# Cross-attention on eight cores: value products with the transposed probabilities stationary, normalisation after them

### What does this kernel compute?

```python
normed = x * rsqrt(mean(x**2, -1) + 1e-6) * norm_w
q = split_heads(normed @ wq)                 # 16 heads of 64
k = split_heads(ctx_1024 @ wk)
v = split_heads(ctx_1024 @ wv)
scores = einsum("bhqd,bhkd->bhqk", q, k)
attn = softmax(scores, -1)
ctx = einsum("bhqk,bhkd->bhqd", attn, v)
out = x + merge_heads(ctx) @ wo
```

### What does the change do?

In tiles 0 to 5 the probabilities stay unnormalised when they are transposed. The value product takes the transposed probabilities (128 keys x 128 queries) as the stationary operand and 64 columns of the values as the moving one, so its result has queries on the partitions and the 64 columns of a head side by side. VectorE inverts the sums of two heads at once, multiplies the result by them while it copies it out of PSUM to `ctx_n`, and a new unit of the plan, CX, transposes that tile on TensorE into the layout of before, some units later; ScalarE copies it to `ctx_raw`, and GpSimd splits it as before. Tiles 6 and 7 are as before, but the scores of tile 7 are followed by the CX of tile 5.

```diff
--- before.py
+++ after.py
@@ -121,6 +121,7 @@
         minus_max = sb("minus_max", [P, NH], fp32)
         den = sb("den", [P, NH], fp32)
         rec = sb("rec", [P, NH], fp32)
+        ctx_n = sb("ctx_n", [P, 2, P], fp32)
         ctx_raw = sb("ctx_raw", [P, 2, Q], fp32)
         ctx_hl = sb("ctx_hl", [P, 2, NT, Q], f32r)
         osb = sb("osb", [P, D], fp32)
@@ -202,13 +203,16 @@
                 ("wk", 2), ("Q", 0), *W(0, 6, 7), ("wv", 2), ("wv", 3),
                 *scores(0), *K(2), *V(1, 0, 2),
                 *T(0), *scores(1), *W(2, 0, 1, 2), ("PV", 0),
-                *T(1), *scores(2, *K(3)), ("wk", 3), ("Q", 1), ("PV", 1),
-                *T(2), *scores(3, *K(4)), ("wo", 0), *W(2, 3), ("PV", 2),
-                *T(3), *scores(4, *K(5)), *V(2, 4, 6), ("PV", 3),
-                *T(4), *scores(5, *K(6)), ("wo", 1), *V(3, 4), ("PV", 4),
-                *T(5), *scores(6, *K(7)), *V(3, 6), ("PV", 5),
-                *T(6), *scores(7), ("O",), ("PV", 6), *T(7), ("OM",), ("PV", 7), ("OL",)]
-        UNITS = [u for u in plan if u[0] in ("X", "Q", "K", "V", "W", "T", "PV", "O")]
+                *T(1), *scores(2, *K(3)), ("wk", 3), ("CX", 0), ("Q", 1), ("PV", 1),
+                *T(2), *scores(3, *K(4)), ("CX", 1), ("wo", 0), *W(2, 3), ("PV", 2),
+                *T(3), *scores(4, *K(5)), ("CX", 2), *V(2, 4, 6), ("PV", 3),
+                *T(4), *scores(5, *K(6)), ("CX", 3), ("wo", 1), *V(3, 4), ("PV", 4),
+                *T(5), *scores(6, *K(7)), ("CX", 4), *V(3, 6), ("PV", 5),
+                *T(6), ("S", 7), ("CX", 5), *E(14), *E(15), ("O",), ("PV", 6), *T(7), ("OM",), ("PV", 7), ("OL",)]
+        UNITS = [u for u in plan if u[0] in ("X", "Q", "K", "V", "W", "T", "PV", "CX", "O")]
+
+
+        EARLY = NT - 2
         KEYS = [u for u in UNITS if u[0] == "K"]
 
         LATE_VALUES = [u for u in plan[plan.index(("PV", 0)):] if u[0] in ("V", "W")]
@@ -287,10 +291,10 @@
                 nc.gpsimd.tensor_tensor(dst, raw, hi.bitcast(fp32), ALU.subtract).then_inc(done, 1)
 
 
-            for what, *i in [u for u in plan if u[0] in ("wk", "wv", "wo", "PV")]:
+            for what, *i in [u for u in plan if u[0] in ("wk", "wv", "wo", "CX")]:
                 i = i[0]
-                if what == "PV" and i < NT - 2:
-                    pool.wait_ge(*freed(number("PV", i)))
+                if what == "CX":
+                    pool.wait_ge(*freed(number("CX", i)))
                     nc.gpsimd.tensor_copy(ctx_hl[:, 0, i], ctx_raw[:, i % 2]).then_inc(early_hi, 1)
                     pool.wait_ge(early_hi, i + 1)
                     lo(ctx_hl[:, 1, i], ctx_raw[:, i % 2], ctx_hl[:, 0, i], early_lo)
@@ -383,15 +387,16 @@
                                            ).then_inc(aux_free[BANKS[n]], 1)
                         continue
                     evacuate(n, probs_T[:, j, :, rows(half)], bank(n).rearrange("p (k q) -> p k q", q=DK))
+                elif what == "CX":
+                    t = i[0]
+
+                    if t >= 2:
+                        act.wait_ge(early_lo, t - 1)
+                    evacuate(number("CX", t), ctx_raw[:, t % 2], bank(number("CX", t))[:, 0:Q])
                 elif what == "PV":
                     t = i[0]
                     n = number("PV", t)
-                    if t < NT - 2:
-
-                        if t >= 2:
-                            act.wait_ge(early_lo, t - 1)
-                        evacuate(n, ctx_raw[:, t % 2], bank(n)[:, 0:Q])
-                    else:
+                    if t >= EARLY:
                         act.wait_ge(*ready(n))
                         nc.scalar.copy(ctx_hl[:, 0, t], bank(n)[:, 0:Q]).then_inc(ctx_hi, 1)
 
@@ -414,10 +419,14 @@
                 lo(q_hl[:, 1, tiles], bank(n).rearrange("p (n q) -> p n q", q=Q),
                    q_hl[:, 0, tiles]).then_inc(aux_free[BANKS[n]], 1)
 
+            def invert_sums(t):
+                dve.wait_ge(p_ready, 2 * t + 2)
+                nc.vector.reciprocal(rec[:, 2 * t:2 * t + 2], den[:, 2 * t:2 * t + 2]).then_inc(rec_done, 1)
+
             def normalise(h):
                 dve.wait_ge(p_ready, h + 1)
                 nc.vector.reciprocal(rec[:, h:h + 1], den[:, h:h + 1]).then_inc(rec_done, 1)
-                dve.wait_ge(rec_done, h + 1)
+                dve.wait_ge(rec_done, h - EARLY + 1)
                 nc.vector.tensor_scalar(probs[:, h % 2], probs[:, h % 2], rec[:, h:h + 1], None,
                                         ALU.mult).then_inc(pn_ready, 1)
 
@@ -468,8 +477,21 @@
                         dve.wait_ge(s_ready, h + 1)
                         nc.vector.tensor_reduce(minus_max[:, h:h + 1], S[h % 2].rearrange("p b k -> p (b k)"), AX.X,
                                                 ALU.max, negate=True).then_inc(max_done, 1)
-                elif what == "N":
+                elif what == "N" and i[0] >= 2 * EARLY:
                     normalise(*i)
+                elif what == "N" and i[0] % 2 == 1:
+                    invert_sums(i[0] // 2)
+                elif what == "PV" and i[0] < EARLY:
+                    t = i[0]
+                    n = number("PV", t)
+                    dve.wait_ge(*ready(n))
+                    dve.wait_ge(rec_done, t + 1)
+                    if t >= 2:
+                        dve.wait_ge(*ready(number("CX", t - 2)))
+                    nc.vector.tensor_tensor(ctx_n[:, t % 2].rearrange("p (j d) -> p j d", d=DK),
+                                            bank(n)[:, 0:P].rearrange("p (j d) -> p j d", d=DK),
+                                            rec[:, 2 * t:2 * t + 2, None].to_broadcast([P, 2, DK]),
+                                            ALU.mult).then_inc(aux_free[BANKS[n]], 1)
                 elif what == "T" and i[0] >= NH - 2 and i[1] == 1:
 
                     h, half = i
@@ -605,7 +627,10 @@
                     if half == 0:
 
                         continue
-                    pe.wait_ge(pn_ready, h + 1)
+                    if h < 2 * EARLY:
+                        pe.wait_ge(p_ready, h + 1)
+                    else:
+                        pe.wait_ge(pn_ready, h - 2 * EARLY + 1)
                     for k in range(KT):
                         for q in range(2):
                             last = nc.tensor.transpose(bank(n - 1 + q)[:, DK * k:DK * k + DK],
@@ -617,6 +642,15 @@
                     for unit in UNITS:
                         if unit[0] in ("V", "W") and unit[1] * VW == t * P:
                             pe.wait_ge(*freed(number(*unit)))
+                    if t < EARLY:
+                        for j in range(2):
+                            for half in range(KH):
+                                pe.wait_ge(*freed(number("T", 2 * t + j, half)))
+                            for k in range(KT):
+                                last = mm(bank(n)[:, DK * j:DK * j + DK], probs_T[:, j, k],
+                                          v[:, k, P * t + DK * j:P * t + DK * j + DK], start=(k == 0), stop=(k == KT - 1))
+                        last.then_inc(aux_ready, 1)
+                        continue
                     for k in range(KT):
                         for j in range(2):
                             if 2 * t + j == NH - 1 and k in (part.start for part in LAST_PARTS):
@@ -628,6 +662,9 @@
                             last = mm(bank(n)[rows(j), 0:Q], v[:, k, P * t + DK * j:P * t + DK * j + DK],
                                       probs_T[:, j, k], start=(k == 0), stop=(k == KT - 1))
                     last.then_inc(aux_ready, 1)
+                elif what == "CX":
+                    pe.wait_ge(*freed(number("PV", i[0])))
+                    nc.tensor.transpose(bank(n)[:, 0:Q], ctx_n[:, i[0] % 2], ident[:]).then_inc(aux_ready, 1)
                 elif what == "O":
                     output(range(NT - 2), n).then_inc(aux_ready, 1)
                 elif what == "OM":
```

### What does the profiler show before the change?

The page is one execution under the profiler, slowest core; times in us unless marked ns, Lnnn a source line. Parts: engine busy times, 40 slices in busy tenths (PEclk is TensorE's granted clock), DMA queues, the critical chain, the costliest instruction groups (busy, mean ns, idle before and its releaser), DMA issues.

```text
span 101.4 us, 2266 instructions; the slowest of 8 cores (99.9 to 101.4 us)
## 1 busy us (share of the span) xinstructions
PE 95.3 (94%) x934; PEld 81.9 (81%) x934; DVE 55.3 (55%) x91; ACT 61.8 (61%) x119; POOL 16.2 (16%) x28
## 2 busy tenths in 40 slices
PE   4986999999999999999999999999999999999980
PEld 4975988887798788879978897999798889988860
DVE  0542747020785393089619927990697199368811
ACT  5433972536596686659586955914596866457510
POOL 2000231060800000200620091002004600200000
PEclk9999998889999999999999999999999999999998
DMA  2999999900000000000000000000000000000001
GB/s 67 202 243 268 325 333 313 347 29 0 0 0 0 6 0 0 0 10 0 3 0 0 6 0 0 0 0 6 0 0 0 6 0 0 0 6 0 0 0 52
DMA packets 2025, 5.64 MB, mean 56 GB/s; under 512 B 224, under 2 KB 480, under 8 KB 1888
## 3 DMA queue, kind: packets, MB, share of 16 engines
q1 hardware_dynamic: 2016, 5.51, 17.9%
HBM read 5.37 MB, written 0.13 MB: 54 GB/s over the span
## 4 chain that ended last, share of the span: by engine, by line
PE 87%; DMA 7%; SPq 1%; ACT 1%; issue 1%; DVE 0%
PE ps L503 43%; PE ps L628 15%; PE ps L598 12%; PE ps L611 9%; DMA raw<-stream 7%; PE ps L541 4%; PE ps L517 4%; SPq L267 1%; ACT c_hl L347 1%; DVE osb L489 0%; ACT ctx_hl L396 0%; PE ps L533 0%
## 5 line engine op out<-in xcount | busy, mean ns | idle before, releaser
L469 DVE TENSOR_REDUCE minus_max<-ps 128x1 f32<-128x1024 f32 x16 | 18.8, 1220 | 24.3 <-PE ps L598 24.3
L503 PE MATMUL ps<-wv_hl,c_hl 128*128 128x256 f32 (+1 forms) x144 | 25.2, 327 | 0.5 <-ACT wv_hl L357 0.5
L503 PE MATMUL ps<-c_hl,wk_hl 128*128 128x512 f32 (+1 forms) x108 | 24.5, 375 | 1.0 <-ACT c_hl L347 1.0
L503 PEld LDWEIGHTS ps<-wv_hl,c_hl 128*128 128x128 f32 x144 | 21.5, 193 | 3.3 <-issue 1.0
L331 ACT ACTIVATE probs<-ps,minus_max 128x1024 f32<-128x1024 f32 x16 | 17.9, 1118 | 9.1 <-DVE minus_max L469 9.1
L503 PEld LDWEIGHTS ps<-c_hl,wk_hl 128*128 128x128 f32 x108 | 18.3, 188 | 6.4 <-issue 3.3
L336 ACT COPY probs_T<-ps 128x512 f32<-128x512 f32 x29 | 15.0, 601 | 2.9 <-PE ps L611 2.9
L628 PE MATMUL ps<-probs_T,v 128*64 128x128 f32 x256 | 16.0, 276 | 0.0
L628 PEld LDWEIGHTS ps<-probs_T,v 128*64 128x64 f32 x256 | 14.0, 137 | 1.5 <-issue 0.7
L598 PE MATMUL ps<-k_hl,q_hl 64*128 64x512 f32 x96 | 13.3, 405 | 0.0
L421 DVE TENSOR_SCALAR probs<-probs,rec 128x1024 f32<-128x1024 f32 x16 | 12.1, 753 | 0.6
(11 more groups left out here) (43 smaller groups left out, 59.1 us busy)
## 6 DMA issues: line engine op xcount, KB each, us to landing
raw<-stream SPq DMA_DIRECT2D x3, 512.0 KB, 9.9
raw<-stream SPq DMA_DIRECT2D x3, 384.0 KB, 10.1
raw<-stream SPq DMA_DIRECT2D x4, 256.0 KB, 9.1
raw<-stream SPq DMA_DIRECT2D x1, 1024.0 KB, 13.0
raw<-stream SPq DMA_DIRECT2D x1, 385.0 KB, 7.1
raw<-stream SPq DMA_DIRECT2D x1, 128.0 KB, 3.3
out<-osb SPq DMA_DIRECT2D x1, 128.0 KB, 1.7
```

Of the source, the lines that this page charges most:

```text
L469: nc.vector.tensor_reduce(minus_max[:, h:h + 1], S[h % 2].rearrange("p b k -> p (b k)"), AX.X, ALU.max, negate=True).then_inc(max_done, 1)
L503: last = mm(dst, lhs(l, c), rhs(r, c), start=(m == 0), stop=(m == len(terms) - 1))
```

### What were the times without the change?

| what | value |
|---|---|
| time, median of 3 runs | 103.01 us (102.84 to 103.99) |
| profiled execution: its own time | 103.19 us |
| span of its slowest core (8 cores: 99.9 to 101.4 us) | 101.4 us |
| PE (TensorE matmuls) busy | 95.3 us, 94% of the span |
| PEld (weight loads) busy | 81.9 us, 81% |
| ACT (ScalarE) busy | 61.8 us, 61% |
| DVE (VectorE) busy | 55.3 us, 55% |
| POOL (GpSimd) busy | 16.2 us, 16% |
| chain that ended last: share of PE | 87% |

### What was predicted before the run?

The prediction took TensorE to bound the kernel: 2.8 us more for value products and 0.7 us for context transpositions, summed as 3.4 us and taken as 3.0, on 103.0 us. It forecast 106.0 us, range 103.9 to 108.0.

### What happened to the run time?

Run time went up by 9.8%.

The change makes the kernel slower: 113.46 us (median of 4 runs, 113.16 to 114.3) against 103.43 us for the kernel before, run beside it; the ratio is 1.098, with a 95% interval of 1.089 to 1.108. The forecast was 106.0 us.

A forecast was written before the change was run, and what follows sets the result against it.

The forecast's parts named there:

- TensorE bounds the stretch: Where the change acts, the chain of waits is only TensorE lines; its longest waits are 1.5 us at the start, 0.4 us in the output.
- the twelve normalisations: Twelve of sixteen 753 ns normalisations spared on VectorE, about 9.0 us of its own time, were claimed to lie off the path.
- context transpositions: Six added on TensorE, forecast at about 112 ns each from the query products, 0.7 us together.
- The tail: At the output, the last early context arrives late, but five tiles of output products stand ahead of it.
- the pace of the load: New value products, paced like probability transpositions at 74 ns a pair: 2.36 us for 32, 0.46 us more per tile, 2.8 in six.
- The whole sum: Value products' 2.8 us plus context transpositions' 0.7 us, given as 3.4 us; 3.0 taken, as the load may hide a little better.
- the price of the move: Query products' 112 ns for 128 columns, halved to 56 ns for the new value products' half columns: 1.79 us for 32.
- the one that it named: Load hides wholly, value products gain 0.11 us per tile, transpositions eat it, time stays 103.0 us; within 1% had chance 0.12.

### Why was the prediction wrong?

**The main cause.** The new value product is bound by loading its stationary operand. Each of its 32 matmul records a tile loads 128 columns of float32, which takes 110 ns, and moves only 64 columns, which do not fill that time. With half of the columns loaded and the same 64 moved (the rows of the result that belong to the other half left out), a tile took 2.01 us instead of 3.52, and the kernel 104.96 us beside 103.95 for the kernel before on that chip. With twice the columns moved and written against the same load, a tile took 3.57 us. So the load sets the pace: of the 10.0 us that the change costs, 9.0 went when the load was halved. The form before needed 1.90 us a tile; it had as many records, but each loaded 64 columns and moved 128.

The section "LDWEIGHTS (loading the stationary operand)" of the Trainium skill's page "TensorE: Matmul & The Clock Gate" puts a load at its columns divided by 1.2, in ns, whatever the number of rows: 107 ns for 128 columns. The trace agrees, with 110 ns a record over 128 rows and 116 ns a pair over row halves of 64. For 64 columns the rule of that section of the Trainium skill makes 53 ns, an estimate; 63 ns was measured. The probability transposition does not agree: 128 columns over 64 rows, at 71 ns a pair.

**What held.** TensorE bounds the stretch, and the twelve normalisations that VectorE is spared, 753 ns each, lie off the path: VectorE's busy time fell from 55.3 to 47.9 us and none of it came back. Five of the six context transpositions cost the 0.11 us each that was forecast; as that price was taken from a record of a product, and transpositions pace differently, the match is partly luck. The tail held too: the output waits 0.4 us in all, as before, although the last early context is ready late.

**The step that failed: the pace of the load.** The forecast took it from the probability transposition, which loads 128 columns and moves 64 at 74 ns a pair, and wrote "if a whole-array load paces alike", 2.36 us a tile and 0.46 us more than before. It measured 3.52 and 1.62 more. The transposition was a wrong model because of its operation, not its shape: cut into the same row halves, with the same load and the same moved columns, the value product still took 116 ns a pair. The term was forecast as 2.8 us for six tiles, and was 9.7. The whole sum, 3.4 us, was then lowered to 3.0 without a row that said so.

The trace of the kernel before had a sign that the transposition loads differently (weight loads by form: busy us, mean ns of one record, idle time before; L628 is the value product, L598 the scores, L611 the transposition, L541 the query products):

```profile
L628 PEld LDWEIGHTS ps<-probs_T,v 128*64 128x64 f32 x256 | 14.0, 137 | 1.5 <-issue 0.7
L598 PEld LDWEIGHTS ps<-k_hl,q_hl 64*128 64x128 f32 x96 | 9.3, 186 | 1.1 <-issue 0.4
L611 PEld LDWEIGHTS ps<-ident,probs 64*128 64x128 f32 x256 | 8.9, 139 | 1.5 <-issue 1.5
L541 PEld LDWEIGHTS ps<-xnT,raw 128*128 128x128 f32 x32 | 4.3, 207 | 0.2
```

A load of 128 columns in the transposition lasted 139 ns, as long as a load of 64 columns in the value product (137); the scores, with the same 64 x 128, took 186. The loads of the new value product lasted 192 ns, and cut into row halves 188. These records overlap and so are no paces, but they put the new product with the other products and not with the transposition. Why a transposition loads more quickly stays open.

**The step behind it: scaling a row in which two things overlap.** The query products load 128 columns and move 128, at 112 ns. The forecast read that as the price of the move, and halved it to 56 ns for half the columns. But the row only shows the larger of load and move. Read as the load, it stays 112 ns however few columns are moved: 32 x 112 ns is 3.58 us a tile, 10.1 us more in six, and with 0.7 us for the context transpositions 103.0 + 10.8 = 113.8 us. That was the strongest rival on the slow side, in rows that the forecast quoted; the one that it named went to the fast side, and its range ended at 108.0 us.

**What load and move share.** Another reading of 110 ns was that a load over all rows must wait for the running matmul, half of the time each. Moving twice the columns cost 2 ns a record, so the two overlap on the same rows. The page "TensorE: Matmul & The Clock Gate" of the Trainium skill, in "Step-by-step: what each phase is for", has loads pulled ahead of running matmuls when they go to the background weight buffer. The 112 ns agree with such an overlap; which buffer a load went to, no run shows.

### What carries over to other kernels?

When two operands are exchanged, count the columns loaded as well as those moved: a record of a float32 product with 128 loaded columns took 110 to 112 ns here, whether it moved 64 columns or 128, and a call has two records. The form with 64 columns on the stationary side and 128 moved, 59 ns a record, was the quicker one. A row in which two things overlap gives an upper bound for both and may be scaled by neither alone; look for a row that changes one of them, and price both readings where there is none. Before a row lends its price, compare its load records too, not only its shape. Time saved on an engine off the chain pays for nothing on the engine that is the chain.

### What did the runs show of the hardware?

- A float32 product of 128 loaded columns keeps 110 ns a record with 64 columns moved and 112 ns with 128; with 64 loaded and 64 moved it keeps 63 ns.
- Two row halves of 64 load side by side (58 ns a record, 116 a pair), so halving the rows of this product gained nothing, and with a second bank to free the kernel took 119.45 us.
- A transposition and a product of the same load and the same moved columns pace differently: 71 against 116 ns a pair, with load records of 139 against 188 ns. The reason stays open.
